# The setup of a persistent memory in eleven steps inside the first pair's attention

## The diff under test

The memory chain is cut into eleven steps, `past_weights` to `past_gradients`, which stand at fixed places in the first round of each engine's program; later rounds leave them out. They use PSUM banks 4 to 7, where the chain used 0 to 7, and their inputs and buffers lie in the arena `front` in place of `middle`. No engine waits for `m_done` any more. SyncE loads x first, then the weights of the projections with a semaphore of their own, then the rest, with the loads into cleared tiles in between. What the prologue prepared besides (tap rows, tap matrices, casts) moves into the first round as well; ScalarE waits for the masks and all loads ahead of its first tanh.

```diff
-            return part("middle", name, *shape)
+            return part("front", name, *shape)
...
+        first_loads, loads = loads, []  
...
             pool.sem_inc(once("filled"), 1)
-            pool.wait_ge(once("m_done"), 1)
...
         @block.vector
-            dve.wait_ge(loaded, 16 * len(loads))
+            dve.wait_ge(once("loaded_first"), 16 * len(first_loads))
...
+            def tap_rows():
+                dve.wait_ge(once("cleared_in"), 16 * len(cleared_loads))
+                dve.tensor_copy(tap_row[:, :, 0:NQ], fir_w[:, 1:].rearrange("p (g s) -> p s g", s=4)).then_inc(once("diagonals"), 1)
+            def tap_matrices():
+                dve.wait_ge(loaded, 16 * len(loads))
...
+                dve.wait_ge(once("tap_cols"), 16 * 16)
+                dve.tensor_tensor(tap_w.rearrange("p c g m -> p c g m"), ...
...
-            dve.wait_ge(once("m_done"), 1)
-            dve.wait_ge(once("diagonals"), 4)
...
             def body(first, second, k):
                 if first:
                     convolve_v()
+                    if not second:
+                        tap_rows()
...
                     beta_out()
+                    if not second:
+                        past_weights()
+                        tap_matrices()
                     scale_k()
                     scale_q()
                     scale_kb()
                     scale_vb()
+                        past_keys()
...
                     inverse_out()
+                        past_scores()
...
                     scan_operands(1)
+                        past_probabilities()
...
                     scan_steps(9, 15)
+                        past_attended()
+                        past_turned()
+                        past_inner()
...
                     gate_halves()
+                        past_error()
...
                     product(3)
+                        past_slopes()
                     product(4)
...
                     add_others(1)
+                        past_gradients()
...
         @block.scalar
+            def constants():
+                act.wait_ge(once("filled"), 2)
+                act.wait_ge(loaded, 16 * len(loads))
...
                     raw_q(1)
+                        constants()
                     beta_half()
...
                     solved(1)
+                        past_exp()
...
                     gate_inner(1)
+                        past_hidden()
...
         @block.tensor
-            pe.wait_ge(prepared, 3)
+            pe.wait_ge(prepared, 1)
...
             def project_v():
+                pe.wait_ge(once("loaded_first"), 16 * len(first_loads))
...
             def filter_taps(n):
                 if n == 0:
+                    pe.wait_ge(once("diagonals"), 5)
                     pe.wait_ge(s("kq_norm"), 1)
                     pe.wait_ge(s("vs"), 16 * 16)
...
                     project_beta()
+                        past_weights()
                     key_squares()
                     query_squares()
+                        past_keys()
...
                     key_products(3)
+                        past_scores()
...
                     state_inputs(1)
+                        past_probabilities()
+                        past_attended()
...
                     filter_statistics()
+                        past_turned()
...
                     other_statistics()
+                        past_inner()
...
                     gate_logits(1)
+                        past_answer()
...
                     expand_weights(2)
+                        past_error()
...
                     expand_weights(6)
+                        past_gradients()
...
         @block.sync
+            take_x(0, x_in)
+            for dst, src in first_loads:
+                sp_.dma_start(dst, src, allow_slow_non_contiguous=True).then_inc(once("loaded_first"), 16)
+            for dst, src in loads[:8]:
+                sp_.dma_start(dst, src, allow_slow_non_contiguous=True).then_inc(loaded, 16)
             sp_.wait_ge(once("filled"), 1)
             for dst, src in cleared_loads:
                 sp_.dma_start(dst, src, allow_slow_non_contiguous=True).then_inc(once("cleared_in"), 16)
+            for dst, src in loads[8:]:
+                sp_.dma_start(dst, src, allow_slow_non_contiguous=True).then_inc(loaded, 16)
...
-            take_x(0, x_in)
             sp_.wait_ge(once("diagonals"), 1)
```

More of the change, by code:

```diff
@@ L133, in program @@
         mem_in = sb("mem_in", [NM, D])
[L134 to L146, removed]
+        m_q = part("front", "m_q", NM)
+        m_v = part("front", "m_v", H, DH + 1)
+        m_sc = part("front", "m_sc", H, NM)
+        m_st = part("front", "m_st", 2, H)
+        m_prT = part("front", "m_prT", H, NM)
+        m_ao = part("front", "m_ao", D)
+        m_aoT = part("front", "m_aoT", NM)
+        m_swaT = part("front", "m_swaT", NM)
+        m_aT = part("front", "m_aT", 4, NM)
+        m_eT = part("front", "m_eT", NM)
+        m_e = part("front", "m_e", D)
+        m_zb, m_a, m_th, m_t1 = (part("front", n, FH) for n in ("m_zb", "m_a", "m_th", "m_t1"))
+        zero_in, expand_in = part("front", "zero_in", T)[0:64], part("front", "expand_in", S7, P)[0:64]
         dn = sb("dn", [P, 4, P])
@@ L572, in _ @@
[L572 to L587, removed]
@@ new lines, in tap_matrices @@
+            def tap_matrices():
+                dve.wait_ge(loaded, 16 * len(loads))
+                dve.tensor_scalar(w_on[:, :], w_o[:, :], norm_col[:, 0:1], None, ALU.mult).then_inc(once("diagonals"), 1)
+                dve.wait_ge(once("filled"), 2)
+                for dst, src in ((halves[:, :], zero_in), (expand[:, :, :], expand_in)):
+                    dve.tensor_copy(dst, src).then_inc(once("diagonals"), 1)
+                dve.wait_ge(once("tap_cols"), 16 * 16)
+                dve.tensor_tensor(tap_w.rearrange("p c g m -> p c g m"), tap_col[:, :, 0:NQ].unsqueeze(3).broadcast_to([P, H, NQ, DH]),
+                                  eye_quad[:, :].unsqueeze(1).unsqueeze(1).broadcast_to([P, H, NQ, DH]), ALU.mult).then_inc(once("diagonals"), 1)
@@ new lines, in past_weights @@
+            def past_weights():
+                for n, dst in enumerate((upT, w1T, w2T, aw)):
+                    dve.wait_ge(once("turned"), n + 1)
+                    dve.tensor_copy(dst[:, :, :], banks(4 + n).rearrange("p (m c) -> p m c", c=P)).then_inc(once("turned_sb"), 1)
+                dve.wait_ge(once("turned"), 5)
+                dve.tensor_copy(memT[:, :], banks(4)[:, 0:NM]).then_inc(once("turned_sb"), 1)
+                dve.tensor_copy(xe[:, :, 0:NM], banks(4)[:, 0:NM].unsqueeze(1).broadcast_to([P, NB, NM])).then_inc(once("turned_sb"), 1)
+                dve.memset(dzsum[NM:P, :], 0.0)
@@ new lines, in past_keys, with past_scores @@
+            def past_keys():
+                dve.wait_ge(once("m_pe"), 1)
+                dve.tensor_copy(m_q, banks(5)[:, 0:NM]).then_inc(once("m_dve"), 1)
+                dve.tensor_copy(ke[:, :, 0:NM], banks(5)[:, NM:2 * NM].unsqueeze(1).broadcast_to([P, NB, NM])).then_inc(once("m_dve"), 1)
+                dve.memset(m_v[0:NM, :, DH:DH + 1], 1.0)
+                dve.tensor_copy(m_v[0:NM, :, 0:DH], banks(5)[0:NM, P:P + D].rearrange("p (h d) -> p h d", h=H)).then_inc(once("m_dve"), 1)
+            def past_scores():
+                dve.wait_ge(once("m_pe"), 2)
+                dve.tensor_tensor(m_sc[0:NM, :, :], banks(4, 4)[0:NM].rearrange("p (h k) -> p h k", h=H)[:, :, 0:NM],
+                                  wmask[0:NM, NM:].unsqueeze(1).broadcast_to([NM, H, NM]), ALU.add).then_inc(once("m_dve"), 1)
+                dve.wait_ge(once("m_dve"), 4)
+                dve.tensor_reduce(m_st[0:NM, 0, :], m_sc[0:NM, :, :], AX.X, ALU.max).then_inc(once("m_dve"), 1)
+                dve.wait_ge(once("m_dve"), 5)
+                dve.tensor_tensor(m_sc[0:NM, :, :], m_sc[0:NM, :, :], m_st[0:NM, 0, :].unsqueeze(2).broadcast_to([NM, H, NM]),
+                                  ALU.subtract).then_inc(once("m_dve"), 1)
@@ new lines, in past_probabilities, with past_attended @@
+            def past_probabilities():
+                dve.wait_ge(once("m_pe"), 3)
+                dve.tensor_copy(m_prT[0:NM, :, :], banks(4)[0:NM, 0:H * NM].rearrange("p (h q) -> p h q", h=H)).then_inc(once("m_dve"), 1)
+            def past_attended():
+                dve.wait_ge(once("m_pe"), 4)
+                pv = banks(5)[0:NM, 0:H * 33].rearrange("p (h e) -> p h e", h=H)
+                dve.reciprocal(m_st[0:NM, 1, :].unsqueeze(2), pv[:, :, DH:DH + 1]).then_inc(once("m_dve"), 1)
+                dve.wait_ge(once("m_dve"), 8)
+                dve.tensor_tensor(m_ao[0:NM, :].rearrange("p (h e) -> p h e", h=H), pv[:, :, 0:DH],
+                                  m_st[0:NM, 1, :].unsqueeze(2).broadcast_to([NM, H, DH]), ALU.mult).then_inc(once("m_dve"), 1)
@@ new lines, in past_turned, with past_inner, past_error @@
+            def past_turned():
+                dve.wait_ge(once("m_pe"), 5)
```

(160 more changed lines are left out.)

89 lines of the change are left out of this document (11 added, 78 removed).

## The computation

```python
# first stage, for every pair of sequences
q = silu(causal_dwconv(hidden_states @ w_q, conv_q_w))      # k and v in the same way
beta = sigmoid(hidden_states @ w_b)
delta_out = delta_rule_chunkwise(l2norm(q), l2norm(k), v * beta, beta)
firs = [causal_dwconv(v, f) for f in (fir1, fir3, fir7, fir15, fir31)]
weights = softplus(gelu(concat(hidden_states, stats) @ gate_w1 + gate_b1) @ gate_w2 + gate_b2)
...
# second stage, the helpers that use the memory rows
def _swa(x_in, wq, wk, wv, wo): ...         # window attention
def _mlp(w1, b1, w2, b2, x):
    return silu(x @ w1.T + b1) @ w2.T + b2
```

## The kernel as it stood

| what | value |
|---|---|
| time, median of three (range) | 1503.66 us (1502.64 to 1504.1) |
| the profiled execution, its time | 1500.3 us |
| its span in the trace | 1498.6 us |
| granted TensorE clock, mean | 0.85 of full speed |
| busy share TensorE / VectorE / ScalarE / GpSimd | 73% / 53% / 37% / 15% |
| instructions | 30500 |
| last copy of the memory chain ends, first work of the loop begins | 63.3 us |

### Its profile

The page is one execution under the profiler, slowest core; times in us unless marked ns, Lnnn a source line. Parts: engine busy times, 40 slices in busy tenths (PEclk is TensorE's granted clock), DMA queues, the critical chain, the costliest instruction groups (busy, mean ns, idle before and its releaser), DMA issues. The chain is left out here.

```text
span 1498.6 us, 30500 instructions
## 1 busy us (share of the span) xinstructions
PE 1101.1 (73%) x12753; PEld 712.1 (48%) x12753; DVE 793.1 (53%) x1921; ACT 559.7 (37%) x1033; POOL 220.3 (15%) x280
## 2 busy tenths in 40 slices
PE   1676745987985795997598698666877299899780
PEld 1323523546542455643355653445334187789780
DVE  1375056583176776148567318633343353469566
ACT  0241324433434522443533343322334064656550
POOL 4000010000022000003000003100120404446334
PEclk9988656987998898899698799766999699999995
DMA  3220001200000200000210000320001122323321
GB/s 74 81 61 2 4 0 28 61 15 4 16 1 14 60 30 3 17 1 0 58 32 15 4 16 1 95 96 9 6 15 42 49 73 68 113 68 95 95 79 56
DMA packets 64240, 58.30 MB, mean 39 GB/s; under 512 B 16368, under 2 KB 52008, under 8 KB 64040
## 3 DMA queue, kind: packets, MB, share of 16 engines
q1 hardware_dynamic: 60008, 47.96, 11.0%
q0 software_dynamic: 4096, 8.40, 1.8%
HBM read 28.84 MB, written 21.63 MB: 34 GB/s over the span
## 5 line engine op out<-in xcount | busy, mean ns | idle before, releaser
L484 POOL TENSOR_TENSOR dzsum<-dzsum,front 128x512 f32<-128x512 f32 x32 | 50.6, 1581 | 559.4 <-DVE front L1001 559.4
L2131 PE MATMUL PS<-middle,late_host 128*32 128x512 f32 x960 | 107.5, 600 | 5.4 <-ACT middle L1595 4.2
L2743 PE MATMUL PS<-w2e,hT 128*128 x736 | 101.0, 282 | 8.7 <-DVE middle L1338 3.3
L1920 ACT ACTIVATE hT<-PS,middle 128x128 f32<-128x128 f32 x368 | 105.1, 379 | 2.7 <-PE PS L2732 1.4
L2743 PEld LDWEIGHTS PS<-w2e,hT 128*128 128x128 f32 x736 | 93.1, 196 | 17.6 <-issue 17.6
L2732 PE MATMUL PS<-xt,middle 128*128 128x128 f32 x736 | 99.9, 280 | 1.4 <-issue 1.4
L2732 PEld LDWEIGHTS PS<-xt,middle 128*128 128x128 f32 x736 | 92.4, 197 | 2.0 <-issue 2.0
L548 POOL DMA_INDIRECT middle<-os_d,idx x64 | 64.3, 1004 | 108.2 <-DMA os_d<-middle 88.4
L2080 PE MATMUL PS<-middle 32*32 32x64 f32 (+1 forms) x3072 | 51.2, 229 | 36.1 <-issue 36.1
L1338 DVE TENSOR_TENSOR middle<-PS,w2e 128x128 f32<-128x128 f32 x92 | 26.5, 288 | 89.0 <-PE PS L2743 87.2
L1913 ACT ACTIVATE xt<-PS 128x128 f32<-128x128 f32 x92 | 25.7, 279 | 112.6 <-PE PS L2724 112.6
(11 more groups left out here) (467 smaller groups left out, 2481.7 us busy)
## 6 DMA issues: line engine op xcount, KB each, us to landing
middle<-v_pad SPq DMA_DIRECT2D x64, 135.0 KB, 2.9
xs_d<-_attn_hidden_states_dram SPq DMA_DIRECT2D x2, 1472.0 KB, 8.9
middle<-xs_d SPq DMA_DIRECT2D x4, 576.0 KB, 5.0
os_d<-middle SPq DMA_DIRECT2D x4, 576.0 KB, 3.4
x_tc<-_attn_hidden_states_dram SPq DMA_DIRECT2D x4, 512.0 KB, 4.0
x_d<-front SPq DMA_DIRECT2D x4, 512.0 KB, 3.0
x2T_d<-xe SPq DMA_DIRECT2D x4, 512.0 KB, 3.6
swaT_d<-front SPq DMA_DIRECT2D x4, 512.0 KB, 2.9
```

What stands on the lines that cost most here:

```text
L484: pool.tensor_tensor(dzsum[:, :], dzsum[:, :], dz[:, t % 2, :], ALU.add).then_inc(s("dzsum"), 1)
L1920: act.activation(hT[g % 2][:, m * P:(m + 1) * P], banks(1 + g % 2)[:, m * P:(m + 1) * P], ACT.Relu, bias=w1s[:, g % 4, FH + m:FH + m + 1]) ...
L2131: mm = pe.matmul(banks(bank)[DH * c:DH * c + DH], tap_w[:, c, FIRQ[k] + q, :], vs[:, c, b, at:at + L], start=(q == 0), stop=(4 * q + 3 == k))
L2743: mm = pe.matmul(banks(6 + g % 2)[:, 0:D], hT[g % 2][:, m * P:(m + 1) * P], w2e[:, :, :].rearrange("p e f -> p (e f)")[:, bass.ds(expert(g ...
```

## Timing with the edit

The edit saved 1.2% of the run time.

| what | before | after |
|---|---|---|
| time, median of four (range) | 1503.88 us (1502.64 to 1504.7) | 1486.01 us (1481.9 to 1487.55) |
| ratio, 95% interval | | 0.9878, 0.9856 to 0.9899 |
| the profiled execution, its time | 1500.3 us | 1481.9 us |
| its span | 1498.6 us | 1480.2 us |
| mean granted clock | 0.85 | 0.837 |

A forecast was written before the change was run, and what follows sets the result against it. The first pair was taken to wait for the serial memory chain, mostly waiting rather than work. Of 44 us, 33 remain at the taps; less 11 for the steps and slower taps, 1503.7 - 22 = 1482 us, range 1468 to 1492.

The forecast's parts named there:

- 26.2 us was forecast: Value convolution in the first pair: starts at about 26.2 us instead of 70.55, behind GpSimd's masks and pads, 44 us earlier.
- The step that missed: Shifted copies of v: issued by about 53 us, landing at 55 to 60, partly behind the row transfers; taps near 57.
- 33 us at that point: Gain left at the first filter taps, forecast to start near 57 us instead of 90.46.
- The steps' cost: The eleven memory steps in the first round, with slower taps, give back 11 us of the gain.
- 1 for slower taps: First filter taps on TensorE: slower after TensorE has been idle, within the 11 us given back.
- 1 at the scores: Score steps on VectorE: they fall into its idle time around the solve and cost 1 us.
- 3 at the inner step: Inner step on TensorE: stands ahead of the gate's product and costs 3 us.
- 1 at Silu: ScalarE's Silu steps in the first round: they cost 1 us.
- 5 in VectorE's product stage: VectorE's product stage, on which ScalarE waits 22.55 us: some seven added passes of 0.68 us each, 5 us.
- The way to a slower kernel: Steps pay the old chain again at handovers, some 27 us, taps 10 us later: about 1508 us; slower had 0.03.

## Afterwards

### Why the prediction was right in its direction, and where a step missed

**The main cause of the gain** is that the first pair no longer waits for the memory chain. Before, GpSimd's pads waited 37.56 us for the chain's last copy, and the value convolution started at 70.55 us. After, it starts at 26.07 us, as soon as the masks and the pads are written (26.2 us was forecast). Of these 44.5 us, 16.05 are left at the end of the first round, and the kernel was 17.9 us faster. With the first projection alone held back to the last load, 16.2 us later, the convolution and the taps came only 2.4 us later: what counts is the chain's removal, and GpSimd's masks bound the start behind it.

**The step that missed: when the copies of v land.** The prediction put the first filter taps near 57 us, with copies landing at 55 to 60 us, and counted on 33 us at that point; the taps started at 63.67 us and 26.8 us were left. The mechanism was named (the copies stand behind the two big row transfers in SyncE's queue), the size was too small. Before, SyncE, which did not wait for the chain, had sent the rows at 38.34 us, while the chain still ran, and they cost nothing; now they went out at 41.09 us, straight ahead of the copies. The copies took 9.0 to 10.9 us from issue to landing where they had taken 2.9, because they need some 11 us of their own at about 200 GB/s once the rows are through at 51 us, so that they could not catch up. With the row transfers moved behind the copies the taps started at 54.18 us, and the kernel took 1472.94 us against 1481.16, 8.2 us less: this order alone cost what the prediction missed and more. The Trainium skill, DMA: Bandwidth & Descriptors, section Queues, rings and completion order, says that each DMA engine takes descriptors in the order of its ring. The trace agrees as far as it shows the order of the traffic: about 400 GB/s of row traffic first, the copies' 200 GB/s behind it.

**The steps' cost was sized right in sum at the end of the first round, one term by luck.** Forecast were 11 us in all: 1 for slower taps, 1 at the scores, 3 at the inner step, 1 at Silu, 5 in VectorE's product stage. In the first trace the lead over the kernel before (how much earlier the same work starts) fell by 1.4 us from the taps to the key products (8.60 us of taps for 7.07, at a granted clock of 0.50 to 0.83), by 2.3 to the scan's result, by 2.0 to the gate, by 0.4 to softplus and by 4.7 to the squares: 10.7 us. Two more traces of the same kernel give 1.8 and 2.5, 0.6 and 1.1, 3.0 and 3.1, 0.4 and 0.6, and 4.7 both times: 10.4 and 12.0 us. The last term came out for reasons other than those forecast, seven memory passes of VectorE of 0.68 us each: three short ones fell into a wait and cost nothing, five cost 4.86 us, of which one took 2.86 us instead of 0.67 beside GpSimd's add of two products, 1.0 us was a wait for TensorE's own memory products, and 1.1 us came back as VectorE's sum no longer ran beside that add. With the steps from the scores on left out, the squares started 7.3 us earlier in one pair of traces and 8.7 us in the other.

**What stays open** is whether these 7 to 9 us reach the end. Without the steps the kernel took 1482.76 and 1484.47 us in the median, with them 1481.16 and 1481.76 in the same sets. One traced execution without the steps kept the time won (1473.32 us in all), the other lost it in later rounds (1483.33 us), and no run here shows why. For the transfers' order it is otherwise: 10.3 us at the end of the first round became 8.2 us of the total.

**The sum.** 33 - 11 = 22 us was forecast and 17.9 us came. By the traces it is 26.8 - 10.7 = 16.1 us at the end of the first round; that the medians differ by 1.8 us more, nearer to the forecast, is luck: from the second round's copies of v to the last stores, the six traces that kept the whole memory chain took between 1222.7 and 1229.5 us, in no order with the change. The range of 1468 to 1492 us holds the time. The way to a slower kernel, the whole chain paid again at its handovers, did not occur: the chain, which had held the first pair until 63.3 us, cost some 11 us spread over the first round, the slower taps included.

### What to carry to other kernels

When a prologue is taken off the critical path, follow the transfers that the first real work needs through the whole queue, and reckon with their rate as well as with their latency: 2.9 MB of rows that are needed only in the last stage stood ahead of copies that gated the first, and cost 8.2 us. Steps that are spread over a running loop cost least where their engine already waits (three short VectorE passes, 0.69 us, cost nothing in a wait for TensorE) and their full length where it is the stage's bound (five passes in VectorE's weighted sum cost 4.86 us). A stretch won early is not yet won at the end: read the stretch behind it in more than one trace.

### What the runs showed of the hardware that was not expected

The copies of v, 135 KB each from on-chip memory to on-chip memory, moved at about 190 to 250 GB/s whether or not other transfers had stood ahead of them, while the row transfers ahead of them showed some 400 GB/s. A VectorE pass with two operands in on-chip memory took 2.86 us instead of 0.67 when it started 0.03 us behind a GpSimd add of 2.34 us, and ended 0.55 us behind that add: this looks like waiting for the add and not like running slowly beside it. The kernel before shows the same: a VectorE sum that takes 1.23 us alone started 1.08 us into such an add, took 2.36 us and ended 1.08 us behind it. The Trainium skill, SBUF — State Buffer, section SBUF: two separate sides, says that such a pass and a GpSimd operation that reads there share a port pair, which the one that starts first holds for its whole length; the trace agrees, 2.34 + 0.55 us. And one kernel's executions scattered by more than the change's own finer terms: without the memory steps from the scores on, 1473.32 us at a mean granted clock of 0.843 and 1488.28 us at 0.832. The clock alone does not order the times: the kernel before took 1493.03 us at 0.842 and 1506.74 us at 0.847.
